# First feed-forward product of a graph-attention layer: four f32 matmuls per group in place of twelve on split operands

**Profiler page.** How to read it: one execution, slowest core, us unless ns; L and a number is a source line. 1 busy time by engine, 2 the same in 40 slices (tenths; PEclk the granted TensorE clock), 3 DMA queues, 4 the chain that set the end, 5 groups by cost and what they waited for, 6 DMA issues and landing times.

```text
span 1105.2 us, 27666 instructions
## 1 busy us (share of the span) xinstructions
PE 1072.4 (97%) x9622; PEld 1003.5 (91%) x9622; DVE 972.0 (88%) x3404; ACT 879.2 (80%) x2736; POOL 361.0 (33%) x494
## 2 busy tenths in 40 slices
PE   8989999999999999999999999999999999999985
PEld 8878999999999999999999999999999999999975
DVE  4578888999998999998899999899999899998897
ACT  5558878878877888887887887887887788888676
POOL 1332333322333322333323233333233332233442
PEclk9999999999999999999999999999999999999999
DMA  8000000010000000000000000000000000000000
GB/s 279 20 20 21 21 30 2 29 30 30 29 28 13 16 28 28 28 28 27 1 28 28 28 28 28 0 28 28 28 28 28 7 21 28 28 19 20 1 21 30
DMA packets 27893, 32.37 MB, mean 29 GB/s; under 512 B 2710, under 2 KB 23450, under 8 KB 27594
## 3 DMA queue, kind: packets, MB, share of 16 engines
q1 hardware_dynamic: 27200, 31.47, 9.2%
q10 hardware_dynamic: 650, 0.34, 0.1%
HBM read 23.41 MB, written 8.39 MB: 29 GB/s over the span
## 4 chain that ended last, share of the span: by engine, by line
PE 91%; DVE 3%; ACT 3%; issue 1%; DMA 0%; POOL 0%; POOLq 0%; DVEq 0%; ACTq 0%
PE b L445 24%; PE d L436 16%; PE b L452 12%; PE d L615 11%; PE d L573 5%; PE b L436 4%; PE b L689 3%; PE d L484 3%; PE b L670 3%; PE b L563 2%; PE b L463 1%; PE b L466 1%; PE b L626 1%; PE b L533 1%; PE b L606 1%
## 5 line engine op out<-in xcount | busy, mean ns | idle before, releaser
L907 ACT ACTIVATE qk_p<-d,qk_max 128x128 f32<-128x128 f32 x480 | 171.3, 436 | 1.1 <-DVE qk_max L1368 1.1
L1222 POOL TENSOR_TENSOR h_res<-h_res,b_r 128x256 f32<-128x256 f32 x64 | 51.6, 826 | 309.9 <-ACT h_res L937 309.9
L907 ACT ACTIVATION_READ_ACCUMULATOR qk_p<-d,qk_max 128x1 f32 x480 | 132.8, 277 | 0.0
L615 PE MATMUL d<-add_pt,wh 128*128 128x128 f32 x1024 | 127.6, 278 | 0.5 <-issue 0.3
L615 PEld LDWEIGHTS d<-add_pt,wh 128*128 128x128 f32 x1024 | 119.1, 192 | 7.0 <-issue 6.3
L445 PE MATMUL b<-wo_w_high,gat_gp_high 128*128 128x258 f32 x504 | 123.8, 283 | 1.0 <-issue 1.0
L445 PE MATMUL b<-wo_w_low,gat_gp_high 128*128 128x258 f32 x504 | 123.8, 283 | 0.0
L1208 POOL TENSOR_TENSOR vare<-mv,eps 128x2 f32<-128x2 f32 x96 | 33.9, 353 | 273.8 <-DVE mv L1339 273.8
L1368 DVE CUSTOM_DVE_ANT_0 d<-d,mask 128x128 f32<-128x128 f32 x480 | 120.8, 326 | 0.3 <-issue 0.3
L1256 POOL TENSOR_TENSOR gat_gp_low<-gat_g,gat_gp_high 128x1024 fp32r<-128x1024 f32 x32 | 76.1, 2378 | 119.5 <-ACT gat_gp_high L997 119.5
L942 ACT ACTIVATE wh<-d 128x1024 f32<-128x1024 f32 x64 | 67.9, 1063 | 52.0 <-PE d L436 51.9
(11 more groups left out here) (249 smaller groups left out, 3532.2 us busy)
## 6 DMA issues: line engine op xcount, KB each, us to landing
x_in<-in_xT SPq DMA_DIRECT2D x32, 256.0 KB, 3.2
x_res<-in_x SPq DMA_DIRECT2D x32, 256.0 KB, 3.2
out_x<-out_s SPq DMA_DIRECT2D x31, 256.0 KB, 2.2
gat_g<-in_W_headsT SPq DMA_DIRECT2D x1, 1024.0 KB, 5.3
wh<-in_W_heads SPq DMA_DIRECT2D x2, 512.0 KB, 8.8
qk_p<-in_W_outT SPq DMA_DIRECT2D x1, 1024.0 KB, 10.4
shared<-in_W_out SPq DMA_DIRECT2D x1, 1024.0 KB, 12.7
qk_pt<-in_w SPq DMA_DIRECT2D x2, 256.0 KB, 9.0
```

Of the source, the lines that this page charges most:

```text
L615: mm = pe.matmul(ps[:, k * P:(k + 1) * P], wh[:, b, k * P:(k + 1) * P], add_pt[:, k // KC, b, :], start=True, stop=True)
L907: a = act.activation(qk_p[:, r, ob, b, :], at(f"qk_scores_{half}", g)[:, j * P:(j + 1) * P], ACT.Exp, bias=mx[:, j:j + 1], scale=-1.0, acc ...
```

**Timings so far.**

| What | Value |
|---|---|
| time, median of 3 | 1108.72 us (1106.6 to 1108.73) |
| profiled execution, its time / its span | 1107.02 us / 1105.2 us |
| TensorE (PE) busy | 1072.4 us, 97% |
| weight loads (PEld) busy | 1003.5 us, 91% |
| VectorE (DVE) busy | 972.0 us, 88% |
| ScalarE (ACT) busy | 879.2 us, 80% |
| chain that ended last | PE 91%, DVE 3%, ACT 3%, issue 1% |
| mean granted TensorE clock | 0.999 |

**Task.**

```python
h = elu(_gat_heads(x, adj, W_heads, a_heads))            # 4 heads of 256
out = elu(_gat_heads(concat(h), adj, W_out, a_out))      # 256 features
ffn = jnp.maximum(out @ w1 + b1, 0.0) @ w2 + b2          # out @ w1 is the product that changes
x = _layernorm(x + _layernorm(ffn + out) * gamma + beta)
x = _layernorm(x + attention(x, adj, Wq, Wk, Wv, Wo))    # 8 heads of 32
```

**Patch.**

`ffn1` multiplies the unsplit f32 rows `gat2_g` by unsplit f32 weights `w1_w`: two output halves times two chunks of the contraction, four matmuls of 256 columns, in place of twelve. The tiles `gat2_gp` and the second `w1_w` tile go, with `gat2_high` on ScalarE and `gat2_low` on VectorE in every iteration and in the tail. `w1` is loaded straight into its tile; it is no longer copied and split in the preparation. `ffn1` waits for the rows themselves (`gat2_ready`).

```diff
-        w1_w = parts("w1_w", [P, KC, F])
+        w1_w = sb("w1_w", [P, KC, F])
...
-        gat2_gp = parts("gat2_gp", [P, KC, G, P])
...
-        small_w = [(w1, w1_w), (w2, w2_w), (WqT, wq_w), (WkT, wk_w), (WvT, wv_w), (WoT, wp_w)]
+        small_w = [(w2, w2_w), (WqT, wq_w), (WkT, wk_w), (WvT, wv_w), (WoT, wp_w)]
...
+                    sp.dma_start(w1_w[:], w1.rearrange("(k p) n -> p k n", p=P)).then_inc(prepared["small_landed"], 16)
...
             def ffn1(g, it):
                 pe.wait_ge(*read("ffn1", it, g))
                 ps = at("ffn1", g)
-                pe.wait_ge(act_done["gat2_high"], g.plus(1).value())
+                pe.wait_ge(dve_done["gat2_ready"], g.plus(1).value())
                 for fc in range(KC):
-                    product = (ps[:, fc * F:(fc + 1) * F],
-                               chunks(gat2_gp, lambda t, k: t[:, k].rearrange("p b n -> p (b n)")),
-                               chunks(w1_w, lambda t, k: t[:, k, fc * P:(fc + 1) * P]), False)
-                    high_products(*product)
-                    pe.wait_ge(dve_done["gat2_low"], g.plus(1).value())
-                    mm = low_products(*product)
+                    for k in range(KC):
+                        mm = pe.matmul(ps[:, fc * F:(fc + 1) * F], w1_w[:, k, fc * P:(fc + 1) * P],
+                                       gat2_g[:, k].rearrange("p b n -> p (b n)"), start=(k == 0), stop=(k == KC - 1))
                 mm.then_inc(pe_done["ffn1_done"], 1)
...
-            def gat2_high(g):
-                act.wait_ge(dve_done["gat2_ready"], g.plus(1).value())
-                act.activation(gat2_gp[0][:], gat2_g, ACT.Copy).then_inc(act_done["gat2_high"], 1)
...
-            def gat2_low(g):
-                dve.wait_ge(act_done["gat2_high"], g.plus(1).value())
-                dve.tensor_tensor(flat(gat2_gp[1][:], "k b n"), flat(gat2_g, "k b n"),
-                                  flat(gat2_gp[0][:], "k b n").bitcast(F32), ALU.subtract).then_inc(dve_done["gat2_low"], 1)
```

More of the change, by code:

```diff
@@ L247, in build @@
         stage_f = sb("stage_f", [P, KC, P])
-        small_w = [(w1, w1_w), (w2, w2_w), (WqT, wq_w), (WkT, wk_w), (WvT, wv_w), (WoT, wp_w)]
-        small_all = 16 * (len(small_w) + 8)
+        small_w = [(w2, w2_w), (WqT, wq_w), (WkT, wk_w), (WvT, wv_w), (WoT, wp_w)]
+        small_all = 16 * (len(small_w) + 9)
         def small_stage(i):
@@ L283, in build @@
                         "add2_exp p2_t_ready qk_pt_ready_0 qk_pt_ready_1 p_t_ready_0 p_t_ready_1 x1_t_high "
-                        "gat2_exp gat2_high slope_0 slope_1 add2_sum_f gat_exp_0 gat_exp_1 q_ready k_ready "
+                        "gat2_exp slope_0 slope_1 add2_sum_f gat_exp_0 gat_exp_1 q_ready k_ready "
                         "mha_t_high v_ready gat_high_0 out_ready h_t_ready")
@@ L290, in build @@
                         "leaky2 add2_max_ready add2_rec_ready add2_norm x1_t_low "
-                        "gat2_ready gat2_low qk_rec_ready_0 qk_rec_ready_1 qk_norm_0 qk_norm_1 "
+                        "gat2_ready qk_rec_ready_0 qk_rec_ready_1 qk_norm_0 qk_norm_1 "
                         "gat_ready_0 gat_ready_1 gat_high_1 gat_low_1 mha_t_low y2_ready y2_stats y2_mv")
@@ L725, in body @@
                         for oc in range(KC):
-                            mm = pe.matmul(bank["d1"][:, 512 + fc:513 + fc], small_stage(0)[:, oc, fc * P:(fc + 1) * P],
+                            mm = pe.matmul(bank["d1"][:, 512 + fc:513 + fc], w1_w[:, oc, fc * P:(fc + 1) * P],
                                            ones[:, 0:1], start=(oc == 0), stop=(oc == KC - 1))
@@ L1039, in body @@
                     slope(0, g["A"])
-                if D:
-                    gat2_high(g["D"])
                 if A:
@@ L1117, in _ @@
             out_rows(last[5])
-            gat2_high(last[2])
             slope(0, last[0])
@@ L1137, in _ @@
             v_copy(last[3])
-            gat2_high(last[1])
             hid_parts(last[1])
@@ L1150, in _ @@
             gat2_exp(last[0])
-            gat2_high(last[0])
             out_rows(last[4])
@@ L1579, in body @@
                     leaky(0, g["A"])
-                if D:
-                    gat2_low(g["D"])
                 if A:
@@ L1689, in _ @@
             qk_minus_max(0, last[3])
-            gat2_low(last[2])
             gat_low_1(last[1])
@@ L1718, in _ @@
             gat_high_1(last[0])
-            gat2_low(last[1])
             gat_low_1(last[0])
@@ L1740, in _ @@
             qk_minus_max(0, last[2])
-            gat2_low(last[0])
             y1_moments(last[1])
```

**Outcome.** Change in run time: +0.46%.

The kernel became slower, by about a third of what was forecast: 1113.17 us median of 10 runs against 1108.14 us of before in the same comparison, ratio 1.0046, 95% interval 1.0034 to 1.0057 (3.8 to 6.3 us). The prediction was 1122.5 us, range 1116 to 1127.

What follows compares the result with a forecast made beforehand. TensorE was taken to bound the kernel: +0.35 us running cost and 0.1 to 0.2 us for format changes, about 0.5 us times 32, +16 us, less 2, gave +14 us, 1122.7 us; predicted 1122.5 us, range 1116 to 1127.

Steps and rivals of the forecast that it cites:

- what bounds: Whole loop: TensorE sets the time, busy 795.78 of 800 us; work taken off ScalarE and VectorE is worth almost nothing.
- the running cost: Changed product on TensorE: 0.22 us per f32 record of 256 columns, eight records 1.75 us, +0.35 us a group.
- The rival: Changed product: 0.112 us is weight load, so 0.117 us a record, product 0.94 us, kernel about 1093 us; faster had 0.07.
- passing from float32r to f32 and back: Around the changed product on TensorE: changing formats both ways costs 0.1 to 0.2 us a group.
- every group at full price: All 32 groups: about 0.5 us a group on TensorE, times 32, gives +16 us.
- what came back: One 1.2 us wait for the rounded copy, and perhaps as much again in the tail: -2 us.

**Why the prediction had the sign right and the size wrong.**

**The main cause of the outcome.** TensorE has no slack in the loop (busy 795.7 of 800 us before and after), and the product in f32 is longer on it: 1.73 us for four f32 matmuls of 256 columns against 1.40 us for the twelve float32r ones. A kernel that kept the twelve matmuls and only dropped the two casts (ScalarE's rounded copy and VectorE's remainder) has a loop period of 32.792 us. Between it and the change (33.101 us) lie 0.31 us an iteration, at the same freed work on the other engines. Against the kernel before (32.859 us) 0.24 us remain, which makes 6.3 us in 26 iterations. The whole kernel took 1113.17 us against 1108.14 us, ratio 1.0046 (1.0034 to 1.0057).

**Right: what bounds, and the running cost.** The prediction took the loop as bound by TensorE, and an f32 record of 256 columns as 0.22 us, about twice a float32r matmul, from the growth per column of the float32r ones. It measured 1.73/8 = 0.216 us, and +0.33 us a product against the +0.35 us forecast: 10.6 us in 32 groups against 11.2. The rival, that the 0.112 us of a record at 128 columns is its weight load and 256 columns would cost only 0.117 us, would have made the product 0.94 us; the trace shows 1.73. One f32 matmul thus costs 0.43 us against 0.117 for float32r, 3.7 times. The Trainium skill, "FP8 and Floating Point Precision", section TensorE Precision Notes, names four passes for true FP32; the trace, with 3.7, comes near that.

**Wrong: 0.1 to 0.2 us a group for passing from float32r to f32 and back.** This step failed, and it was worth 3 to 6 us of the 14 forecast (4.8 in the sum). It came from a group of eight f32 records of 128 columns that took 1.09 us behind split products, where 0.9 was taken as its running cost; the prediction gave no row for the 0.9. The 0.19 us left over were read as the entry into f32. They came of a wait, which the trace does not list as idle time. Before, on ScalarE, and then on TensorE:

```profile
515.85 0.45 ACT L1021 ACTIVATE add_pt<-b 128x256 f32<-128x256 f32 x1
```

```profile
516.08 0.40 PE L452 MATMUL b<-x_t_low,wk_w_high 128*128 128x256 f32 x2
516.44 1.13 PE L689 MATMUL b<-add_pt,wh 128*128 128x128 f32 x8
```

The copy of the probabilities that this group reads ends at 516.30 us, and the group starts 0.14 us later; two matmuls 0.12 us apart had started from 516.08 us, so it could have started at 516.32. With that copy moved ahead of a long exponential on ScalarE, the group took 0.89 us in place of 1.08, the period fell by 0.193 us to 32.908 us, and the changed kernel took 1107.94 us, ratio 1.0012 (0.9997 to 1.0028) to before. In that trace the weight loads and matmuls of the group run so:

```profile
514.46 0.98 PEld L686 LDWEIGHTS b<-add_pt,wh 128*128 128x128 f32 x8
514.58 1.05 PE L686 MATMUL b<-add_pt,wh 128*128 128x128 f32 x8
...
515.39 0.48 PE L463 MATMUL b<-pick_r,f_t 128*128 128x256 f32 x2
```

The first load starts 0.12 us ahead of its matmul and the next step 0.81 us behind it. Before, the load could start only at 516.41 us, 0.03 us ahead, and the next step came 0.88 us behind (517.32): 0.12 us are the later start, 0.07 us the group's slower run after it. The group still enters f32 from split products in this run, and takes 0.89/8 = 0.111 us a record, the running cost that the prediction had assumed; nothing is left for the entry. The changed product itself shows the same: the split product behind it took 1.91 us, against 1.92 before. And with the product moved next to other f32 work, the period was 33.102 us against 33.101.

**Wrong: every group at full price.** The prediction multiplied by 32. In the trace the difference is 26 iterations of 0.24 us, 0.66 us for two products in the tail, and nothing for the last, where the chain runs almost wholly over VectorE and ScalarE (40.34 us in both from a copy at 1055 us, 1061 us after, to the last attention product). The three products of the start cost less than they gave back, as below.

**Too small: what came back.** 2 us were forecast, from waits at the start and in the tail; 4.6 came back, as 32 x 0.33 = 10.6 us of running cost left 5.9. In the start the changed kernel reached the same step (157.04 us before) 1.07 us earlier, although it had done three of the longer products, so 2.1 us came back there. Of the 1.07 us, 0.4 stood already at 50 us, ahead of the first product, for which no cause was looked for; the first two products then each gained about 0.5, and the third lost 0.2. At the second, the chain of waits of before runs over the two casts:

```profile
92.47 0.64 ACT gat_gp_high L881
93.13 0.69 DVE gat_gp_low L1359
93.82 0.60 DVE add_p L1345
```

In the changed kernel it goes from the attention scores straight to the product:

```profile
91.19 1.10 PE d L484 x32
92.30 1.92 PE b L508 x8
```

In the loop 0.33 - 0.24 = 0.09 us an iteration came back (2.3 us in all), which the prediction had put at nothing; the casts gone alone show 0.067 of it. Before, TensorE met VectorE's results twice an iteration with no time to spare:

```profile
505.69 0.20 DVE L1487 TENSOR_TENSOR f<-wh,f 128x4 f32<-128x4 f32 x1
507.19 0.73 DVE L1493 TENSOR_SCALAR x<-y,mv,rstd 128x256 f32<-128x256 f32 x2
```

```profile
506.04 0.38 PE L606 MATMUL b<-ident,f 128*4 128x128 f32 x2
508.06 0.63 PE L626 MATMUL b<-ident,x 128*128 128x128 f32 x4
```

Each transpose starts 0.14 or 0.15 us after VectorE's instruction ends (505.89 and 507.92 us), and each took some 0.04 us more than after the change (a bubble). My first explanation, that VectorE's freed time removed these bubbles, fell: with both casts put back beside the f32 product the period was 33.113 us, 0.012 us above the change, and the two transposes took 0.22 and 0.44 us in the chain, as in the change, against 0.26 and 0.48 before. They started 0.43 us after VectorE's instructions had ended. Either cause is enough: with the twelve matmuls kept and only the casts gone the bubbles went too. So the longer product pays for a part of itself, as it gives VectorE about 0.3 us more.

**What the freed work was worth.** Beside the f32 product, with both casts put back, the kernel took ratio 1.0061 (1.0046 to 1.0077) to before; the change itself has 1.0046 (1.0034 to 1.0057). The intervals overlap, so no worth is shown. With the casts gone and the split matmuls kept the ratio was 1.0002 (0.9991 to 1.0012), where 0.996 was expected. Its trace was 3.6 us shorter than that of before. Of these, 1.7 us are in the loop, and 1.4 us stood already at 25 us (the same step began at 24.15 against 25.58 us), ahead of any group's product; it was also the fastest of the kernel's twelve runs. That the medians show no gain goes in part with the granted clock, which was 0.996 in nine of 17 runs of before and in one of these twelve. Runs of equal mean clock differ as the loops do: at 0.996, 1103.41 us against 1104.69 to 1105.60; at 0.993, 1105.84 and 1106.31 against 1107.77 to 1108.06. These are three runs, so a gain of about 1.7 us is likely and not shown.

The predicted sum of 14 us was 0.35 x 32 running, 0.15 x 32 for passages, less 2. The trace has 0.33 x 32 running, nothing for passages, less 4.6 (2.1 in the start, 2.3 in the loop, 0.3 in the tail): 5.9 us.

**What to carry to other kernels.**

Where TensorE is full, compare a split float32r product with a plain f32 one by measured matmul times first: here 12 x 0.117 = 1.40 us against 4 x 0.43 = 1.73 us at 256 columns. Taking the casts off the other engines gave 0.067 us an iteration against these 0.33. Before an excess of one or two tenths of a microsecond in a group is booked as a property of the instruction, look up when its inputs were ready: a start 0.14 us behind the end of the instruction that makes the input is a wait, even if no idle time is listed. Such a wait can be worth nearly as much as the change under study: one swap on ScalarE gave back 0.19 us an iteration, where the change had cost 0.24.

**What the runs showed of the hardware.**

- A plain f32 matmul of 128 rows and 256 columns took 0.43 us in two records of 0.216 us, where a float32r one took 0.117 us. With 2 columns a record cost 1.68/16 = 0.105 us and with 128 columns 0.89/8 = 0.111 us, so up to 128 columns the time hardly depends on them; from 128 to 256 it nearly doubles.
- No cost of changing between float32r and f32 could be found: 1.91 against 1.92 us for the split product behind the changed one, 0.111 us a record for a group of f32 matmuls right behind split ones once its wait was gone, and a period equal within 0.001 us when the product was put beside f32 work.
- A matmul that had to wait for another engine's result started 0.14 to 0.15 us after that engine's instruction ended, three times (515.85 + 0.45 to 516.44, 505.89 to 506.04, 507.92 to 508.06 us), and the trace listed no idle time, since the matmul before it had not ended.
- 0.2 us stand behind the attention scores, whichever product follows: 0.68 against 0.48 us for half the projection, 1.92 against 1.73 us for the f32 product. What causes them was not tried.
